# Reordering the engines' queues of a two-layer attention and mixture-of-experts kernel

## The diff under test

No instruction is added, removed or resized: the lists of ORDER are permuted, on TensorE, ScalarE, VectorE and GpSimd (SyncE's list is only broken into lines anew). The core of it:

- TensorE: the first key product `k.0` goes ahead of the first value product `v.0`, which now follows `turn_n1.0` and `q.1`; `q.1` goes ahead of `k.1`; two of the fills move ahead of `turn_x.0`, three between `k.0` and `turn_n1.0`; `up.0` goes ahead of `values.0`.
- VectorE: `q_low.0` ahead of `take_v.0`, `k_low.0` behind `var_x.1` and `mask_spread.0`; `k_low.1` five places earlier, `norm_x.1` two later.
- GpSimd: `copy_wk.0` ahead of `root.0`; the clearing of the padded values of layer 1, `place.0`, from behind `shift.13` to before `root.1`; `spread_copy.0` ahead of `far.0`; `root.2` ahead of `mask.0`.
- Through the rest of the lists, swaps of neighbours and moves by a few places, some 40 of three or more.

```
     "tensor": """
-        fill.10 turn_x.0 fill.2 q.0 v.0 k.0 turn_n1.0 k.1 q.1 spread.0 spread.1 fill.3 spread.2 fill.1 spread.3 fill.1
-        mix.0 fill.2 scores.0 scores.1 spread.4 scores.2 scores.3 turn_max.0 spread.5 turn_max.1 spread.6 subtract.0
-        subtract.1 spread.7 scores.4 scores.5 turn_x.1 scores.6 scores.7 turn_hid.0 values.0 k.2 turn_max.2 up.0
-        turn_values.0 up.1 subtract.2 logits.0 up.2 turn_max.3 scores.8 v.1 up.3 subtract.3 scores.9 up.4 turn_n1.1
...
+        fill.10 fill.2 turn_x.0 q.0 k.0 fill.1 fill.2 turn_n1.0 q.1 v.0 k.1 spread.0 fill.3 spread.1 spread.2 spread.3
+        fill.1 mix.0 scores.0 scores.1 scores.2 spread.4 scores.3 turn_max.0 spread.5 turn_max.1 spread.6 subtract.0
+        spread.7 subtract.1 scores.4 turn_x.1 scores.5 scores.6 turn_hid.0 scores.7 up.0 values.0 k.2 turn_max.2 up.1
+        turn_values.0 subtract.2 up.2 logits.0 turn_max.3 scores.8 up.3 v.1 subtract.3 scores.9 up.4 turn_n1.1
...
     "scalar": """
-        copy_wq.0 take_x.0 high_q.0 high_k.0 take_n1.0 high_k.1 high_q.1 exp.0 exp.1 take_x.1 take_hid.0 take_values.0
-        high_k.2 hidden.0 tanh.0 hidden.1 exp.2 tanh.1 router_exp.0 hidden.2 tanh.2 hidden.3 exp.3 tanh.3 hidden.4
...
+        copy_wq.0 take_x.0 high_q.0 high_k.0 take_n1.0 high_q.1 high_k.1 exp.0 exp.1 take_x.1 take_hid.0 take_values.0
+        hidden.0 high_k.2 tanh.0 hidden.1 exp.2 tanh.1 hidden.2 tanh.2 hidden.3 router_exp.0 exp.3 tanh.3 take_n1.1
...
     "vector": """
-        var_x.0 norm_x.0 var_n1.0 norm_n1.0 bias0.0 take_v.0 q_low.0 k_low.0 var_x.1 mask_spread.0 mask_spread.1
+        var_x.0 norm_x.0 var_n1.0 norm_n1.0 bias0.0 q_low.0 take_v.0 var_x.1 mask_spread.0 k_low.0 mask_spread.1
         mask_spread.2 mask_spread.3 add_mix.0 q_low.1 partial_max.0 partial_max.1 mask_spread.4 partial_max.2
-        minus_max.0 partial_max.3 mask_spread.5 minus_max.1 norm_x.1 mask_spread.6 var_x1.0 mask_spread.7 k_low.1
-        norm_x1.0 partial_max.4 var_n1.1 partial_max.5 partial_max.6 partial_max.7 minus_max.2 k_low.2 norm_n1.1 bias0.1
...
+        minus_max.0 partial_max.3 mask_spread.5 k_low.1 minus_max.1 mask_spread.6 norm_x.1 var_x1.0 mask_spread.7
+        norm_x1.0 var_n1.1 partial_max.4 partial_max.5 partial_max.6 partial_max.7 minus_max.2 norm_n1.1 k_low.2
...
     "gpsimd": """
-        root.0 copy_wk.0 root.1 far.0 spread_copy.0 mask.0 gain_n1.0 mask.1 half_b1.0 root.2 mask.2 shift.0
-        shift.1 root.3 root.4 mask.3 shift.2 shift.3 gain_n1.1 shift.4 root.5 shift.5 mask.4 shift.6 clear.2 mask.5
-        shift.7 shift.8 mask.6 shift.9 shift.10 mask.7 shift.11 shift.12 shift.13 place.0 root.6 clear.3 shift.14 shift.15
+        copy_wk.0 root.0 place.0 root.1 spread_copy.0 far.0 root.2 mask.0 gain_n1.0 mask.1 half_b1.0 mask.2 shift.0
+        shift.1 root.3 root.4 shift.2 mask.3 shift.3 gain_n1.1 shift.4 root.5 shift.5 shift.6 mask.4 clear.2 mask.5
+        shift.7 shift.8 mask.6 shift.9 shift.10 shift.11 mask.7 shift.12 shift.13 root.6 clear.3 shift.14 shift.15
         root.7 clear.4 root.8 clear.5 gain_hid.2 root.9 gain_hid.3 root.10 root.11
```

More of the change, by code:

```diff
@@ L83 @@
     "sync": """
-        put_high.2 put_low.2 copies_high.2 copies_low.2 put_high.3 put_low.3 copies_high.3 copies_low.3 maxima.2 maxima.3 put_high.4 put_low.4 copies_high.4 copies_low.4 put_high.5 put_low.5 copies_high.5 copies_low.5 maxima.4 maxima.5 store.0 store.1
+        put_high.2 put_low.2 copies_high.2 copies_low.2 put_high.3 put_low.3 copies_high.3 copies_low.3 maxima.2
+        maxima.3 put_high.4 put_low.4 copies_high.4 copies_low.4 put_high.5 put_low.5 copies_high.5 copies_low.5
+        maxima.4 maxima.5 store.0 store.1
@@ L85 @@
     """,
     "tensor": """
-        fill.10 turn_x.0 fill.2 q.0 v.0 k.0 turn_n1.0 k.1 q.1 spread.0 spread.1 fill.3 spread.2 fill.1 spread.3 fill.1
-        mix.0 fill.2 scores.0 scores.1 spread.4 scores.2 scores.3 turn_max.0 spread.5 turn_max.1 spread.6 subtract.0
-        subtract.1 spread.7 scores.4 scores.5 turn_x.1 scores.6 scores.7 turn_hid.0 values.0 k.2 turn_max.2 up.0
-        turn_values.0 up.1 subtract.2 logits.0 up.2 turn_max.3 scores.8 v.1 up.3 subtract.3 scores.9 up.4 turn_n1.1
-        values.1 turn_max.4 up.5 mix.1 scores.10 down.0 q.2 subtract.4 scores.11 down.1 down.2 up.6 turn_max.5 scores.12
@@ L92 @@
[L92 to L116, removed]
@@ new lines @@
+        values.1 mix.1 up.5 turn_max.4 scores.10 q.2 down.0 subtract.4 scores.11 down.1 down.2 up.6 scores.12
+        scores.13 turn_max.5 up.7 turn_hid.1 down.3 down.4 q.3 down.5 down.6 down.7 turn_max.6 spread.8 up.8
+        subtract.5 turn_values.1 spread.9 up.9 spread.10 scores.14 subtract.6 scores.15 spread.11 up.10 down.8 down.9
+        scores.16 turn_max.7 scores.17 k.3 up.11 turn_max.8 subtract.7 values.2 up.12 turn_values.2 scores.18 values.3
+        spread.12 subtract.8 scores.19 spread.13 turn_values.3 scores.20 scores.21 turn_max.9 turn_ao.0 down.10
@@ new lines @@
+        spread.14 down.11 turn_max.10 subtract.9 o.0 up.13 spread.15 subtract.10 scores.22 scores.23 scores.24
+        turn_gates.0 turn_max.11 up.14 b2.0 down.12 subtract.11 down.13 scores.25 up.15 scores.26 scores.27
+        turn_max.12 up.16 down.14 down.15 up.17 logits.1 turn_max.13 subtract.12 values.4 up.18 subtract.13 scores.28
+        turn_x.2 scores.29 turn_values.4 qk.2 up.19 scores.30 scores.31 up.20 values.5 turn_max.14 qk.3 up.21
+        turn_max.15 values.6 subtract.14 turn_values.5 up.22 v.2 turn_values.6 subtract.15 up.23 v.3 most.0 most.1
@@ new lines @@
+        values.7 down.16 down.17 turn_gates.1 most.2 most.3 up.24 down.18 down.19 most.4 most.5 up.25 down.20 down.21
+        up.26 most.6 most.7 down.22 down.23 down.24 down.25 turn_most.2 most.8 most.9 up.27 b2.1 most.10 up.28 most.11
+        score.0 up.29 down.26 most.12 most.13 up.30 down.27 score.1 turn_values.7 up.31 most.14 most.15 values.8
+        turn_ao.1 down.28 o.1 down.29 score.2 score.3 down.30 down.31 turn_most.3 score.4 score.5 turn_values.8
+        values.9 score.6 score.7 values.10 turn_x.3 turn_values.9 score.8 score.9 values.11 turn_values.10 v.4
@@ new lines @@
+        score.10 fill.2 turn_values.11 values.12 turn_ao.2 score.11 turn_values.12 o.2 score.12 fill.1 qk.4 score.13
+        values.13 score.14 score.15 turn_hid.2 values.14 turn_values.13 logits.2 up.32 turn_values.14 values.15 fill.4
+        v.5 up.33 turn_values.15 qk.5 fill.5 most.16 most.17 up.34 down.32 most.18 up.35 turn_ao.3 most.19 down.33
+        most.20 most.21 up.36 o.3 most.22 down.34 up.37 most.23 down.35 up.38 turn_gates.2 most.24 most.25 down.36
+        up.39 b2.2 most.26 most.27 down.37 up.40 down.38 most.28 most.29 up.41 turn_most.4 down.39 up.42 most.30
@@ new lines @@
+        most.31 down.40 up.43 score.16 score.17 down.41 down.42 down.43 score.18 turn_most.5 score.19 values.16
+        score.20 score.21 turn_values.16 values.17 score.22 score.23 turn_values.17 values.18 score.24 score.25
+        turn_values.18 values.19 score.26 score.27 turn_values.19 values.20 turn_ao.4 score.28 score.29 turn_values.20
+        o.4 values.21 score.30 score.31 values.22 turn_values.21 turn_hid.3 up.44 turn_values.22 up.45 up.46 up.47
+        up.48 up.49 logits.3 up.50 down.44 down.45 up.51 up.52 up.53 down.46 down.47 up.54 values.23 up.55 down.48
@@ L118 @@
+        down.49 up.56 down.50 turn_gates.3 down.51 down.52 b2.3 up.57 up.58 down.53 down.54 down.55 down.56 down.57
+        up.59 up.60 up.61 up.62 up.63 down.58 turn_values.23 down.59 down.60 down.61 down.62 down.63 turn_ao.5 o.5
     """,
     "scalar": """
-        copy_wq.0 take_x.0 high_q.0 high_k.0 take_n1.0 high_k.1 high_q.1 exp.0 exp.1 take_x.1 take_hid.0 take_values.0
-        high_k.2 hidden.0 tanh.0 hidden.1 exp.2 tanh.1 router_exp.0 hidden.2 tanh.2 hidden.3 exp.3 tanh.3 hidden.4
-        take_n1.1 take_values.1 tanh.4 high_q.2 exp.4 hidden.5 tanh.5 hidden.6 tanh.6 hidden.7 tanh.7 take_hid.1
@@ L123 @@
[L123 to L127, removed]
@@ L128 @@
-        hidden.24 tanh.24 hidden.25 tanh.25 hidden.26 tanh.26 take_most.2 hidden.27 tanh.27 hidden.28 tanh.28 exp.16
[L129 to L132, removed]
@@ new lines @@
+        hidden.0 high_k.2 tanh.0 hidden.1 exp.2 tanh.1 hidden.2 tanh.2 hidden.3 router_exp.0 exp.3 tanh.3 take_n1.1
+        hidden.4 tanh.4 hidden.5 take_values.1 exp.4 high_q.2 tanh.5 hidden.6 tanh.6 hidden.7 take_hid.1 tanh.7
+        high_q.3 hidden.8 exp.5 hidden.9 tanh.8 tanh.9 exp.6 hidden.10 tanh.10 high_k.3 hidden.11 exp.7 take_values.2
+        tanh.11 take_values.3 exp.8 hidden.12 tanh.12 take_ao.0 exp.9 hidden.13 exp.10 tanh.13 take_gates.0 hidden.14
+        tanh.14 exp.11 hidden.15 tanh.15 hidden.16 tanh.16 hidden.17 tanh.17 exp.12 hidden.18 router_exp.1 exp.13
@@ new lines @@
+        take_values.4 take_x.2 tanh.18 high.2 hidden.19 tanh.19 hidden.20 take_values.5 tanh.20 high.3 hidden.21
+        tanh.21 take_values.6 exp.14 hidden.22 take_v.2 exp.15 tanh.22 hidden.23 tanh.23 take_values.7 take_gates.1
```

(47 more changed lines are left out.)

11 lines of the change are left out of this document (removed).

## The computation

```
x: (16, 256, 128), 16 heads of 8
layer 0: xn = layernorm(x)
  attention: softmax((q k + q pos_emb[clip(r - l, -64, 8)]) / sqrt(8)) v, then Wo, bo
  block:     n = layernorm(xn) g1 + be1;  x1 = xn + n + n mix_w + mix_b
             n = layernorm(x1) g2 + be2;  top 2 of 8 experts by softmax(n router_w)
             x1 + sum of gate_e * (silu(n w1_e + b1_e) w2_e + b2_e)
  x = x + attention + block
layer 1: xn = layernorm(x)
  attention: softmax(q k / sqrt(8)) v, then Wo, bo
  block:     a second attention with its own weights; out1 = layernorm(xn + attention)
             top 2 of 8 experts (gelu); layernorm(out1 + sum)
  x = x + attention + block
```

## The kernel as it stood

| | |
|---|---|
| time, median of 3 runs | 279.8 us (279.67 to 281.43) |
| span of the profiled execution, slowest core | 277.7 us |
| spans of the cores | 273.8 to 277.7 us |
| mean granted TensorE clock of the cores | 0.982 to 0.993 |
| TensorE (PE) busy | 258.2 us, 93% |
| VectorE (DVE) busy | 188.6 us, 68% |
| ScalarE (ACT) busy | 158.3 us, 57% |
| GpSimd (POOL) busy | 62.2 us, 22% |
| chain that ended last, by engine | PE 76%, DVE 10%, ACT 4%, DMA 3%, issue 3% |

### Profiler output for the unedited kernel

One profiled execution on the slowest core, in us unless ns is written; L12 is line 12 of the kernel. 1 busy time (PEld: TensorE's weight loads), 2 busy tenths in 40 slices (PEclk: granted clock), 3 DMA queues, 4 the chain that ended last, 5 costly groups with the idle time before them and its releaser, 6 DMA issues.

```text
span 277.7 us, 6304 instructions; the slowest of 8 cores (273.8 to 277.7 us)
## 1 busy us (share of the span) xinstructions
PE 258.2 (93%) x2387; PEld 217.2 (78%) x2387; DVE 188.6 (68%) x474; ACT 158.3 (57%) x309; POOL 62.2 (22%) x70
## 2 busy tenths in 40 slices
PE   5696989999999989899999999999999999999992
PEld 4475878988988889768887876778788777989992
DVE  2589988997877668698999954468887213164224
ACT  2230358463652664668337767994234999993440
POOL 6384153441543323341000001310000003001000
PEclk9889799999999999999999999999999999999997
DMA  4999797000000000056100000243300000000000
GB/s 98 226 274 269 177 292 235 1 4 1 0 2 2 0 2 0 2 167 175 40 2 19 2 19 2 78 117 99 90 4 20 21 2 2 2 0 20 2 0 19
DMA packets 15117, 17.28 MB, mean 62 GB/s; under 512 B 2080, under 2 KB 10672, under 8 KB 15088
## 3 DMA queue, kind: packets, MB, share of 16 engines
q1 hardware_dynamic: 14288, 16.50, 21.5%
q10 hardware_dynamic: 800, 0.39, 0.5%
HBM read 14.00 MB, written 2.36 MB: 59 GB/s over the span
## 4 chain that ended last, share of the span: by engine, by line
PE 76%; DVE 10%; ACT 4%; DMA 3%; issue 3%; POOL 2%; ACTq 1%; DVEq 0%; POOLq 0%
PE up_bank L1074 13%; PE down_bank L1093 10%; PE value_bank L1093 9%; PE score L1074 6%; PE value_bank L992 5%; PE score L925 5%; PE small L857 3%; PE score L1026 3%; DMA wv<-in_L_attn_Wv 3%; PE score L1040 3%; PE value_bank L985 2%; PE score L912 2%; DVE pm L1285 2%; PE small L849 2%; PE score L966 2%
## 5 line engine op out<-in xcount | busy, mean ns | idle before, releaser
L602 ACT ACTIVATE probs<-score 128x1024 f32<-128x1024 f32 x48 | 47.8, 1025 | 15.8 <-PE score L966 11.6
L1074 PE MATMUL up_bank<-hidT,w 128*128 128x256 f32 x176 | 46.9, 389 | 1.2 <-ACT half_up L577 0.8
L724 POOL TENSOR_TENSOR rstd<-ve,half 128x2 f32<-128x2 f32 x12 | 8.6, 720 | 147.5 <-DVE ve L1225 147.4
L577 ACT ACTIVATE half_up<-up_bank,half_b 128x256 f32<-128x256 f32 x64 | 27.0, 476 | 24.2 <-PE up_bank L1074 21.9
L1325 DVE TENSOR_REDUCE most<-score 128x4 f32<-128x1024 f32 x32 | 38.1, 1222 | 3.7 <-PE score L1026 2.3
L1074 PEld LDWEIGHTS up_bank<-hidT,w 128*128 128x128 f32 x176 | 30.2, 190 | 6.8 <-ACT half_up L577 2.2
L1093 PE MATMUL down_bank<-w,hT 128*128 128x128 f32 x256 | 32.9, 277 | 0.0
L1093 PE MATMUL value_bank<-w,hT 128*128 128x128 f32 x256 | 32.8, 277 | 0.0
L1093 PEld LDWEIGHTS down_bank<-w,hT 128*128 128x128 f32 x256 | 31.1, 192 | 1.5 <-issue 0.2
L1093 PEld LDWEIGHTS value_bank<-w,hT 128*128 128x128 f32 x256 | 30.9, 192 | 1.1
L1406 DVE SCALAR_TENSOR_TENSOR hT<-tanh_up,half_up 128x512 f32<-128x512 f32 x32 | 22.7, 715 | 3.8 <-ACT tanh_up L585 2.9
(11 more groups left out here) (173 smaller groups left out, 412.1 us busy)
## 6 DMA issues: line engine op xcount, KB each, us to landing
w<-in_L_ffn_w SPq DMA_DIRECT2D x2, 1024.0 KB, 11.1
w<-in_L_ffn_We SPq DMA_DIRECT2D x2, 1024.0 KB, 11.2
by_head<-halves SPq DMA_DIRECT2D x8, 256.0 KB, 2.6
ks<-by_head SPq DMA_DIRECT2D x12, 128.0 KB, 2.8
qs<-by_head SPq DMA_DIRECT2D x12, 128.0 KB, 2.9
qs<-mostT SPq DMA_DIRECT2D x4, 128.0 KB, 2.7
rows<-in_rows SPq DMA_DIRECT2D x1, 448.0 KB, 5.2
rows<-in_rows SPq DMA_DIRECT2D x1, 320.0 KB, 8.1
```

The costliest lines, as they stand in the source:

```text
L577: last = act.activation(half_up[:, i % 2, ft % 2, :], src, ACT.Identity, scale=0.5, bias=half_b1[:, at])
L602: act.activation(probs[:, x % KEPT, :], src[:, :], ACT.Exp, scale=SCALE).then_inc(probs_ready.sem, 1)
L1074: last = pe.matmul(hidden_bank(i)[:, (ft % 2) * L:(ft % 2 + 1) * L], w1[:, layer_of(f), e, ft * P:(ft + 1) * P], hidT[:, f % B, :], start= ...
```

## Measured

New time over old: 1.0184, so slower.

The reordered kernel is slower: 284.97 us median of 4 runs (283.83 to 285.7) beside 279.74 us (277.81 to 281.43) for the kernel before, a ratio of 1.0184, 95% interval 1.0145 to 1.0224. That is 5.2 us more, on every core: the cores' spans went from 273.8–277.7 us to 280.1–282.6 us, the mean granted clocks from 0.982–0.993 to 0.971–0.987.

A forecast was written before the change was run, and what follows sets the result against it. TensorE was taken as the bound, busy 258.2 of 277.7 us, with removable waits almost only before 38 us. Sum: 279.8 - 1.7 (earlier maxima) - 0.3 (experts' first product) = 277.8 us, range 275.3 to 280.6.

The forecast's parts named there:

- the net of the start: Start of the kernel, up to the first maxima: waits removed less 0.5 us lost, maxima about 1.7 us earlier.
- the stretch from 22 to 38 us: VectorE, busy 14.60 of 16 us there: the stretch is shifted, hardly shortened.
- The wait taken away: TensorE, after the first query product at 8.95 us: key product and two fills run in its 2.08 us wait.
- The clearing: GpSimd, ahead of the second root: 1.8 us, delays that root from 7.9 to about 8.6 us, inside the gap.
- The mix addition: Second sequence's root before the first query mask: gain about 1 us later, holding up this addition; 0.5 us counted lost.
- The values' late product: VectorE's start: the queries' low part no longer stands behind the values, starting at 11.24 us, 1.3 us earlier.
- The key part between two masks: VectorE, at 14.08 us before: moved behind the first spread-query mask, takes 0.7 us of wait off the four masks.
- The first expert product, moved ahead: Stretch from 22 to 38 us: one place earlier, saves perhaps 0.3 us.
- The other side: Lower or longer-lowered TensorE clock, or small dense-middle waits: near 281 us; slower by over 1% given 0.09.

## Looking back

### Why the prediction was wrong

The forecast was 277.8 us, 2 us faster; the kernel takes 285.0 us. The cause is in the first 65 us. With the start of all four lists (up to the first scores) put back as before, 1.30% of the 1.84% of loss was gone, 3.6 us; with the first expert product put back behind the values and the third turn of maxima as well, a further 0.73%, 2.0 us; with all lists back through the first 65 us, a further 0.36%, which is not clear of the noise, and the kernel took 0.9945 of the time before. What is left of the change then is a gain of 0.55%. So the order of the start is the main cause: the clearing of the padded values and a copy put at the head of GpSimd's list, the second sequence's root ahead of the first query mask, the values' product behind other products, the first keys' low part between two masks. The place of the first expert product is the second.

The step that failed is the net of the start. The forecast had the first maxima, VectorE's first reduction of attention scores, 1.7 us earlier, a wait of TensorE taken away less 0.5 us lost on GpSimd; on the median core they begin at 23.3 us and not at 19.1, 4.2 us later. The next step, that the stretch from 22 to 38 us is only shifted and the first expert product saves 0.3 us, failed too: from the first maxima to the third turn of maxima VectorE took 17.8 to 18.4 us, and 15.6 to 16.5 before. No run puts each single move of the start back, so how the start's loss divides among the moves below is read from traces and not shown by times.

**The wait taken away is not there on every core.** The forecast took its gain from TensorE's wait of 2.08 us for the value weights. The page showed the slowest core, core 3, where these weights land late. On the other seven cores the wait was 0 to 0.97 us; in the execution of the kernel with the start put back it was 2.2 to 2.8 us on four cores and 0.7 or less on four. It comes and goes with the landing, and what replaced it came on every core. Core 4 before, from its timelines of VectorE and TensorE:

```profile
5.13 0.97 DVE L1232 TENSOR_SCALAR xn<-X,mv,rstd 128x128 f32<-128x128 f32 x2 [0.90 <-POOL rstd L724]
...
10.03 0.49 DVE L1240 TENSOR_TENSOR vp<-small,rows 128x128 f32<-128x128 f32 x2 [0.61 <-PE small L857]
...
17.57 0.43 DVE L1215 TENSOR_TENSOR x<-x,xn 128x256 f32<-128x256 f32 x1
```

```profile
9.18 0.71 PE L857 MATMUL small<-wv,xT 128*128 128x128 f32 x4 [0.64 <-DMA wv<-in_L_attn_Wv]
```

**The clearing was sized by its own length and not by what it blocks.** The clearing of the padded values, 1.8 us of GpSimd, moved from the middle of the kernel to between GpSimd's first and second root. The forecast had it delay the second root by 0.7 us, inside a gap. Core 4 after, GpSimd and then VectorE:

```profile
6.00 1.80 POOL L782 MEMSET vz<- 128x2048 f32 x1
...
15.42 0.69 POOL L726 TENSOR_TENSOR rstd<-ve,half 128x2 f32<-128x2 f32 x1 [3.58 <-DVE ve L1227]
...
19.77 1.90 POOL L752 TENSOR_TENSOR qm<-qs,const 128x1024 fp32r<-128x1024 f32 x1
```

```profile
5.97 1.97 DVE L1234 TENSOR_SCALAR xn<-X,mv,rstd 128x128 f32<-128x128 f32 x2 [1.33 <-POOL rstd L726]
...
13.63 0.49 DVE L1242 TENSOR_TENSOR vp<-small,rows 128x128 f32<-128x128 f32 x2 [0.59 <-PE small L859]
...
19.79 0.42 DVE L1217 TENSOR_TENSOR x<-n,small 128x256 f32<-128x256 f32 x1 [0.59 <-POOL n L734]
20.36 1.59 DVE L1217 TENSOR_TENSOR x<-x,xn 128x256 f32<-128x256 f32 x1
```

The normalization of x, which everything waits for, starts with the clearing and ends 0.14 us behind it: 1.97 us and not 0.97, on all eight cores. The root itself came later too, by 0.84 us on core 4, as the copy ahead of it waits for its weights. Together the first query product starts 1.8 us later on the median core. The second normalization took 1.17 us and not 0.60 on five of the eight cores, beside two short casts of GpSimd. The Trainium skill, on the page "SBUF — State Buffer" in the section "SBUF: two separate sides", says that GpSimd and VectorE, where VectorE runs in a two-port mode or reads two inputs from SBUF, share one pair of SBUF ports as an exclusive lock held for the whole instruction. The trace agrees with such a hold, though no row tells the mode of the normalization: what took 0.60 us with GpSimd idle took 1.97 us beside a clearing of 1.80. It is not by itself the cause of the time: the copy and the clearing at the head of GpSimd's list, put alone into the kernel before, stretched the normalization just so and moved the first maxima by 2.6 us, and the time was 0.9964. There the slowest core had a wait for the value weights to hide the delay in, and the clearing's leaving the middle gave 0.9 us back. In the changed kernel that wait is gone from the path. With the clearing alone moved back to the middle, up.8, the ninth expert product, came 1.3 us earlier than in the changed kernel, and the wait behind the clearing in the middle took it back.

**The mix addition ran beside a mask.** The forecast counted 0.5 us for the third root ahead of the first query mask. That root waits for the second sequence's variance, which VectorE computes behind the taking of the values, and these came late: GpSimd stood 3.58 us for it on core 4. The first mask came 4.4 us later there (16.19 us and not 11.78), the gain behind it as much, so that the second mask met the addition of the mix: its second sum took 1.59 us and not 0.43. With that root alone put back, the sum took 0.42 us again and the kernel 1.012 of the time before, 0.6% less than the changed one, at intervals that overlap.

**The values' late product was not free.** The forecast saw only that the keys no longer wait. The values' product and the spread queries share one PSUM bank, so the spread products stood behind the taking of the values. With GpSimd's list put back as before, where the first query product starts at 7.7 us as it did (7.6), the taking of the values still came at 12.16 us and not at 10.03 on core 4, behind a wait of 1.45 us, the first spread product at 13.3 and not 12.6 us on the median core, and the first maxima at 20.8 and not 19.1. These 1.7 us are of TensorE's, ScalarE's and VectorE's new starts together; no run has the values' product moved alone.

**The key part between two masks brought a wait of its own.** The low part of the first keys was to take 0.7 us of wait off the masks of the spread queries. TensorE's fourth spread product now waits for the mask behind it, 1.22 us on all eight cores and under 0.1 us before, while the third's wait on core 4 fell from 0.59 to 0.35 us. What this costs in the end no run shows. Core 4:

```profile
17.77 0.48 PE L883 MATMUL down_bank<-qs,spread 128*128 128x256 f32 x2 [1.22 <-DVE qx L1261]
```

**The first expert product, moved ahead, was a loss of 1 to 2 us and not a gain of 0.3.** The forecast took the move for one place. It is three: ahead of the values, the next key product and the third turn of maxima. From 22 to 38 us VectorE sets the pace. The forecast said so and still priced this move by TensorE's work. The product stands ahead of the turn of maxima that VectorE waits for. Core 4 before, then after:

```profile
35.39 0.28 DVE L1298 TENSOR_REDUCE nm<-down_bank 16x32 f32<-16x128 f32 x1 [0.37 <-PE down_bank L959]
```

```profile
40.81 0.28 DVE L1300 TENSOR_REDUCE nm<-down_bank 16x32 f32<-16x128 f32 x1 [2.12 <-PE down_bank L961]
```

The wait is 2.12 us on all eight cores and was 0.37 or less. In the kernel with the start put back, putting the product behind this turn too brought it to 1.25 us and the time from 1.0054 to 0.9981 of that before, 2.0 us by these ratios and 0.9 us by the medians.

**The other side was named with the wrong weight.** The clock falling lower and for longer, or small waits in the dense middle, was the forecast's way to 281 us. It did fall: on the slowest core 0.84 from 8 to 12 us, which was 1.00 before, and 0.71 from 22 to 38 us, which was 0.89; TensorE had waited 1.34 us for the normalized x before the first fall. But the loss is there without it. Core 4 had the same granted clock in both kernels, 1.00 up to 22 us and 0.79 from 22 to 38. Its stretch from 22 to 38 us before, then after (the clock is the third number from the end):

```profile
22.00:38.00 16.00, 13.35 (x95) 11.16 (x95) 14.13 (x36) 5.68 (x10) 7.71 (x7) 0.79 0.93 247
```

```profile
22.00:38.00 16.00, 11.68 (x64) 9.75 (x64) 13.84 (x36) 3.00 (x4) 5.49 (x6) 0.79 0.96 260
```

Its span went from 275.2 to 280.7 us, at a mean clock of 0.983 before and 0.987 after. So this core lost 5.5 us at no lower clock, and cores 2 and 3 of the changed kernel stand alike (0.987, 280.9 and 281.1 us). Cores 0, 1 and 6, where the clock was 0.70 to 0.84 from 8 to 12 us, end at 281.9 to 282.6 us, 1 to 2 us later; cores 5 and 7, where it was 0.83 from 12 to 22 us, at 280.3 and 280.1. The lower clock can have added that to the slowest cores, on top of the cause. The dense middle did not lose: from up.8 to up.24 (the 9th and 25th expert product) it gained 0.6 us, as the clearing no longer stood there ahead of a root that VectorE waits for.
